# Node products moved beside the search for places, row statistics and normalised rows on ScalarE, two sorts per mixing tile

**Profile.** One profiled execution on the slowest core, in us unless ns is written; L12 is line 12 of the kernel. 1 busy time (PEld: TensorE's weight loads), 2 busy tenths in 40 slices (PEclk: granted clock), 3 DMA queues, 4 the chain that ended last, 5 costly groups with the idle time before them and its releaser, 6 DMA issues. The chain is left out here.

```text
span 2311.7 us, 41203 instructions
## 1 busy us (share of the span) xinstructions
PE 1987.4 (86%) x12158; PEld 1683.2 (73%) x12159; DVE 1393.0 (60%) x3030; ACT 604.6 (26%) x1984; POOL 944.5 (41%) x839
## 2 busy tenths in 40 slices
PE   6499899979888888872499999994989579999997
PEld 3397799856666666652499999992556579999997
DVE  8967755268888888877533333334854555555453
ACT  0032333322222222222133333332423211111111
POOL 0233322067777777740234444430111134444443
PEclk9899999979999999995599999997989589999999
DMA  7911000033232323232612222217100712122211
GB/s 218 159 42 34 30 22 23 9 81 62 51 60 51 60 51 59 51 21 91 195 30 34 36 35 35 36 26 248 47 0 1 208 24 34 31 35 32 35 31 18
DMA packets 210521, 135.45 MB, mean 59 GB/s; under 512 B 140732, under 2 KB 190101, under 8 KB 210326
## 3 DMA queue, kind: packets, MB, share of 16 engines
q1 hardware_dynamic: 160320, 81.68, 14.0%
q0 software_dynamic: 40576, 52.03, 13.5%
q10 hardware_dynamic: 9558, 0.90, 0.3%
HBM read 91.31 MB, written 45.09 MB: 59 GB/s over the span
## 5 line engine op out<-in xcount | busy, mean ns | idle before, releaser
L1067 POOL DMA_INDIRECT D_hg<-table,D_pay x440 | 415.3, 944 | 139.0 <-issue 117.6
L1163 PE MATMUL bank<-D_val,D_hot 128*125 128x325 f32 x880 | 282.8, 444 | 5.4 <-issue 3.1
L1831 PEld LDWEIGHTS bank<-E_xT,E_w 128*128 128x128 f32 x2240 | 260.8, 193 | 2.8
L1831 PE MATMUL bank<-E_xT,E_w 128*128 128x128 f32 x2240 | 261.1, 276 | 0.0
L1117 DVE TENSOR_TENSOR G_agg<-G_agg,bank 125x325 f32 x440 | 215.3, 489 | 38.8 <-DVE G_agg L1117 23.3
L591 POOL DMA_INDIRECT slots<-A_sorted,A_dest_i x104 | 103.3, 994 | 310.4 <-DVE A_sorted L319 281.5
L1652 POOL DMA_INDIRECT out_dram<-E_y,M_place x56 | 133.7, 2388 | 224.5 <-DVE E_sel L1665 206.7
L1711 PEld LDWEIGHTS bank<-E_xT,E_w 128*128 128x128 f32 x1792 | 210.3, 193 | 2.8
L1652 POOL DMA_INDIRECT sums<-E_y,M_place x56 | 119.7, 2138 | 222.6 <-DVE E_sel L1665 170.2
L1711 PE MATMUL bank<-E_xT,E_w 128*128 128x128 f32 x1792 | 210.5, 276 | 0.0
L1724 PE MATMUL bank<-M_w_out,E_hT 128*128 x896 | 202.8, 379 | 1.2 <-DVE E_y L1750 1.2
(11 more groups left out here) (392 smaller groups left out, 3281.6 us busy)
## 6 DMA issues: line engine op xcount, KB each, us to landing
W_w_in<-in_L_ffn_w_T SPq DMA_DIRECT2D x32, 341.0 KB
W_w_in<-in_L_ffn_W_T SPq DMA_DIRECT2D x16, 512.0 KB
M_w_out<-in_L_ffn_W_T SPq DMA_DIRECT2D x8, 1024.0 KB
slots<-A_work SPq DMA_DIRECT2D x8, 935.0 KB, 10.2
D_pay<-slots SPq DMA_DIRECT2D x110, 68.0 KB, 2.1
D_hg<-table,D_pay POOLq DMA_INDIRECT x440, 2.5
A_pay<-in_edge_attr SPq DMA_DIRECT2D x16, 400.0 KB, 5.7
xn_rows<-R_xn SPq DMA_DIRECT2D x10, 560.0 KB
```

Of the source, the lines that this page charges most:

```text
L1067: gp.indirect_dma_start(hg[:, b, j, :], None, g["table"], bass.IndirectOffsetOnAxis(ap=pay[:, b, j, AT + 1:PAY].bitcast(I32), axis=0)).the ...
L1163: pe.matmul(bank[4 + j][0:P, 0:VW], hot[:, b % VR, j, :], val[:, b % VR, j, :], start=True, stop=True).then_inc(s_main, 1)
L1831: pe.matmul(out, w13[:, b, c, part, m * 128:(m + 1) * 128], xT[:, b, c, :], start=c == 0, stop=c == 1)
```

**Starting point.**

| | before |
|---|---|
| time, median of 3 runs | 2308.87 us (2308.07 to 2310.31) |
| profiled execution: its own time / its span | 2313.41 / 2311.7 us |
| PE busy (weight loads) | 1987.4 us, 86% (1683.2 us) |
| DVE / ACT / POOL busy | 1393.0 / 604.6 / 944.5 us |
| mean granted TensorE clock | 0.933 |
| stage A, first work to last on x | 0 to 463.7 us |

**Task.**

```python
xn = layernorm(x)                                  # 3125 x 256, no gain
table = [xn @ W, (xn @ W) @ Wl.T or Wr.T]          # 72 columns per node, gathered per edge later
qkv = xn @ w_qkv + b_qkv                           # attention over features: softmax(k.T v) per head,
x1 = xn + q @ softmax(k.T @ v * scale)             # folded into one 256x256 matrix by xn.T @ xn
x = x + x1 + gelu(layernorm(x1) * g + b @ w_fc1 + b_fc1) @ w_fc2 + b_fc2
# and beside it: the 53,125 edges (32 attributes, source, target) are sorted by their source's tile
# of 125 nodes and written to DRAM as "slots", which the edge aggregation reads
```

**Patch.**

1. The one-hot is laid out with the tile number innermost, and a part of `find_places` multiplies in one operation over 2000 elements, not in four over 500. The counting products go through two banks in turn, which frees banks 1, 2, 3 and 6 for the node products. The buffer for the products is no longer part of `work`.
2. One of three 3328-element passes on the way to the scatter's targets goes to POOL.
3. The row statistics (25 `BATCH_NORM_STATS2` of DVE) and the 25 normalised rows are made by ACT: a Copy of each tile with a running sum, a Square with a running sum, an Identity with scale and bias.
4. Node products of two tiles follow each of the sorts 4 to 13, one tile each of 14 to 16, two tiles sort 17. The fold begins after 18 sorts, not 38; each mixing tile has two sorts; the MLP has 32, in 16 tiles.
5. The fold's weights lie behind the one-hot's first part and are loaded earlier.

```diff
@@ sort_buffers, find_places, part_places
-        onehot=half[:, 0:T * EC].rearrange("p (w c) -> p w c", w=T),
+        onehot=half[:, 0:T * EC].rearrange("p (c w) -> p c w", w=T),
-    for i in range(GC):
-        o = v.tensor_tensor(k["found"][...][:, :, i, :], k["onehot"][:, :, cols]...[:, :, i, :], bank[1 + q]..., ALU.mult)
-    o.then_inc(k["s_found"], 1)
+    v.tensor_tensor(k["found"]..., k["onehot"][:, cols, :]..., at.unsqueeze(2).broadcast_to(wide), ALU.mult
+                    ).then_inc(k["s_found"], 1)          # at = bank[4 + q % 2]
@@ gpsimd
+            step_heights(gp, k)                          # step = step * diff, 104 x 3328
             gp.wait_ge(s_filled, 16 * FILLS)
@@ front
-    BODY_AT, FOLD_AT, ATTEND_AT, MLP_AT = 12, 38, 42, 68
+    BODY_AT, FOLD_AT, ATTEND_AT, MLP_AT = 4, 18, 22, 72
+    BODY = [list(range(2 * n, 2 * n + 2)) for n in range(10)] + [[20], [21], [22], [23, 24]]
@@ vector
-            layer_stats(v, g["x"], stats, g["mv"], g["rstd"], s_ln, s_var)
...
             def attend(t, b):
-                sort_step(t + ATTEND_AT + 2, b)
+                sort_step(t * 2 + ATTEND_AT + 2, 0)
                 if inside(t - 1, T):
                     row_stats(t - 1)
+                sort_step(t * 2 + ATTEND_AT + 3, 1)
                 v.wait_ge(s_b_mm, t + 1)
@@ tensor
+            part_places(pe, k, 0, bank)
+            part_places(pe, k, 1, bank)
             sort_group(pe, k, ps_sort, 0, 0)
             sort_group(pe, k, ps_sort, 1, 1)
             pe.wait_ge(k["s_dest"], 1)
             pe.transpose(bank[7][:, 64:64 + GN], k["dest"][:, :], ...).then_inc(k["s_dest_turned"], 1)
...
+            for n in range(2, FOLD_AT):
+                sort_group(pe, k, ps_sort, n, n % 2)
+                if n % 2 and n // 2 + 2 < XP:
+                    part_places(pe, k, n // 2 + 2, bank)
...
+                if n >= BODY_AT:
+                    for t in BODY[n - BODY_AT]:
+                        node_products(t)
+                        if t:
+                            table_rows_of(t - 1)
@@ tensor, attend
-                sort_group(pe, k, ps_sort, t + ATTEND_AT, b)
+                sort_group(pe, k, ps_sort, t * 2 + ATTEND_AT, 0)
                 pe.wait_ge(s_b_xT, t + 1)
...
+                sort_group(pe, k, ps_sort, t * 2 + (ATTEND_AT + 1), 1)
@@ scalar
-            for n in range(BODY_AT):
-                evict_group(act, k, ps_sort, s_scat, n, n % 2)
+            act.wait_ge(s_filled, 16 * FILLS)
+            act.wait_ge(s_x, 16)
+            for t in range(T):
+                cp = act.activation(x1[:, t, 0:D], g["x"][:, t, :], ACT.Copy, accum_out=total[:, t:t + 1])
...
+            evict_group(act, k, ps_sort, s_scat, 0, 0)
+            evict_group(act, k, ps_sort, s_scat, 1, 1)
+            for t in range(T):
+                cp = act.activation(x1[:, t, 0:D], g["x"][:, t, :], ACT.Square, bias=less_mean[:, t:t + 1],
+                                    accum_out=g["rstd"][:, t:t + 1])
...
+            evict_group(act, k, ps_sort, s_scat, 2, 0)
+            evict_group(act, k, ps_sort, s_scat, 3, 1)
+            act.wait_ge(s_var, 1)
+            act.activation(g["rstd"][:, :], g["rstd"][:, :], ACT.Sqrt).then_inc(s_root, 1)
+            act.wait_ge(s_shift, 1)
+            for t in range(4):
+                normalise(t)
+            for n in range(BODY_AT, FOLD_AT):
                 evict_group(act, k, ps_sort, s_scat, n, n % 2)
+                for t in BODY[n - BODY_AT]:
+                    turned(t)
+                    if t:
+                        store_rows(t - 1)
+                    if t + 4 < T:
+                        normalise(t + 4)
```

More of the change, by code:

```diff
@@ L57 @@
 DUMP = 128 * GB
+PLACE_BANK = 4
 HALF = 1.5 * 2 ** 23
@@ L165, in close_stats, with sort_buffers @@
     v.reciprocal(rstd[:, :], rstd[:, :]).then_inc(ready, 1)
-def sort_buffers(st, flat, work):
+def sort_buffers(st, flat):
     half = flat.bitcast(BF16)
     f = dict(
-        onehot=half[:, 0:T * EC].rearrange("p (w c) -> p w c", w=T),
+        onehot=half[:, 0:T * EC].rearrange("p (c w) -> p c w", w=T),
         spread=half[0:GN, T * EC:2 * T * EC][:, 0:XP * XG * T].rearrange("p (g w) -> p g w", w=T),
         step=flat[0:GN, 6600:6600 + 128 * (T + 1)].rearrange("p (k w) -> p k w", k=128),
-        found=work[:, 2000:2000 + XG * GC * T].rearrange("p (c w) -> p c w", w=T),
+        found=st.sb("found_at", [128, XG * GC, T]),
         before_bf=st.sb("before_bf", [128, 128], BF16), ones_bf=st.sb("ones_bf", [128, 128], BF16),
@@ L270, in group_tables, with block_steps, step_heights, block_targets @@
     v.wait_ge(s, 17)
-def block_targets(v, k, lane_no, small):
-    s, sign = k["s_table"], k["sign"]
+def block_steps(v, k, lane_no):
     wide = [GN, 128, T + 1]
     v.tensor_tensor(k["step"], lane_no[0:GN, :].unsqueeze(2).broadcast_to(wide), k["bst"][:, :].unsqueeze(1).broadcast_to(wide),
-                    ALU.is_ge).then_inc(s, 1)
+                    ALU.is_ge).then_inc(k["s_step"], 1)
+def step_heights(gp, k):
+    gp.wait_ge(k["s_step"], 1)
+    gp.tensor_tensor(k["step"], k["step"], k["diff"][:, :].unsqueeze(1).broadcast_to([GN, 128, T + 1]), ALU.mult
+                     ).then_inc(k["s_step"], 1)
+def block_targets(v, k, lane_no):
+    s, sign = k["s_table"], k["sign"]
     v.tensor_scalar(k["dest_at"][:, :], lane_no[0:GN, :], sign[:, 1:2], sign[:, 3:4], ALU.mult, ALU.add).then_inc(s, 1)
+    v.wait_ge(k["s_step"], 2)
+    v.tensor_reduce(k["dest"][:, :], k["step"], AXX, ALU.add).then_inc(s, 1)
     v.wait_ge(s, 19)
[L281 to L284, removed]
     v.tensor_tensor(k["dest"][:, :], k["dest"][:, :], k["dest_at"][:, :], ALU.add).then_inc(k["s_dest"], 1)
@@ L293, in find_places @@
     many = (g1 - g0) * GC
+    at = bank[PLACE_BANK + q % 2][:, 0:(g1 - g0) * T].rearrange("p (g w) -> p g w", w=T)
     v.wait_ge(k["s_places"], q + 1)
-    for i in range(GC):
-        o = v.tensor_tensor(k["found"][:, 0:many, :].rearrange("p (g i) w -> p g i w", i=GC)[:, :, i, :],
-                            k["onehot"][:, :, cols].rearrange("p w (g i) -> p g i w", i=GC)[:, :, i, :],
-                            bank[1 + q][:, 0:(g1 - g0) * T].rearrange("p (g w) -> p g w", w=T), ALU.mult)
-    o.then_inc(k["s_found"], 1)
+    v.tensor_tensor(k["found"][:, 0:many, :].rearrange("p (g i) w -> p g i w", i=GC),
+                    k["onehot"][:, cols, :].rearrange("p (g i) w -> p g i w", i=GC),
+                    at.unsqueeze(2).broadcast_to(wide), ALU.mult).then_inc(k["s_found"], 1)
     v.wait_ge(k["s_found"], 2 * q + 1)
@@ L319, in whole_rows, with group_products @@
     v.tensor_copy(col.bitcast(I32), col).then_inc(k["s_whole"], 1)
-def group_products(pe, k, before, ones, small, bank):
+def group_products(pe, k, ones, small):
     for w in range(T):
@@ L333, in group_products, with part_places @@
     pe.matmul(small[1][0:GN, T:2 * T], ones[0:GN, 0:GN], k["tot"][:, :], start=True, stop=True).then_inc(k["s_chained"], 1)
[L334 to L342, removed]
+def part_places(pe, k, q, bank):
+    g0, g1 = q * XG, min(q * XG + XG, GN)
+    at = bank[PLACE_BANK + q % 2][:, 0:(g1 - g0) * T]
+    if q > 1:
+        pe.wait_ge(k["s_found"], 2 * q - 3)
+    for i in range(GC):
+        pe.matmul(at, k["before_bf"][:, :],
+                  k["onehot"][:, g0 * GC:g1 * GC, :].rearrange("p (g i) w -> p g i w", i=GC)[:, :, i, :],
+                  start=i == 0, stop=False)
+    pe.wait_ge(k["s_spread"], q + 1)
+    pe.matmul(at, k["ones_bf"][0:GN, :], k["spread"][:, g0:g1, :], start=False, stop=True).then_inc(k["s_places"], 1)
 def sort_group(pe, k, out, n, b):
@@ L396, in build @@
         front(nc, a, g)
+        g["time"] = sb("time", [P, T, HD + 1])
         with Stage(nc, "W0") as weights:
@@ L451, in front @@
         work = st.sb("work", [128, T * (D + 1)])
-        k = sort_buffers(st, flat, work)
+        k = sort_buffers(st, flat)
         k["place_count"] = 0
@@ L459, in front @@
         past = st.sb("past", [T - 1, ET])
-        part_of = over_buffer(flat)
+        part_of = over_buffer(flat[:, 0:6600])
+        part_behind = over_buffer(flat[:, 6600:T * EC])
         w72 = st.sb("w72", [128, KC, TAB + NH])
@@ L464, in front @@
         stats = st.sb("stats", [P, T, 6])
+        total, less_mean = st.sb("total", [P, T]), st.sb("less_mean", [P, T])
         xn = st.sb("xn", [P, 2, D])
@@ L468, in front @@
         tab = st.sb("tab", [P, 2, TAB + NH])
-        wkv = part_of(KC, 2 * D)
-        bkv = part_of(1, 2 * D)[0:1, 0, :]
-        wqT = part_of(KC, D)
+        wkv = part_behind(KC, 2 * D)
+        bkv = part_behind(1, 2 * D)[0:1, 0, :]
+        wqT = part_behind(KC, D)
         bq = st.sb("bq", [128, KC])
@@ L474, in front @@
         gram = part_of(KC, D + 1)
-        grow = part_of(1, D)[0:1, 0, :]
+        grow = part_behind(1, D)[0:1, 0, :]
         gwv = part_of(KC, D)
-        gwv_row = part_of(1, D)[0:1, 0, :]
-        logit = part_of(KC, HD)
+        gwv_row = part_behind(1, D)[0:1, 0, :]
```

(166 more changed lines are left out.)

6 lines of the change are left out of this document (3 added, 3 removed).

**Estimate beforehand.** The prediction took stage A to be bounded by x's late arrival at the start and the row buffers' round in mixing. Terms -39 (fold), +52 (mixing), -5 (MLP) gave 8 us more: 2315 us, range 2296 to 2332.

**Outcome.** Slower: a run takes 0.74% more time than it did.

| | before | after |
|---|---|---|
| time, median | 2309.59 us (4 runs, 2308.07 to 2312.43) | 2328.23 us (4 runs, 2326.57 to 2330.63) |
| ratio | | 1.0074, 95% interval 1.006 to 1.0087 |
| profiled execution: own time / span | 2313.41 / 2311.7 us | 2326.57 / 2324.5 us |
| first node product on PE | 115.9 us | 93.5 us |
| first mixing tile on PE | 206.2 us | 173.5 us |

The account below looks back on a forecast made before the run.

Parts of the forecast that it names:

- 52 us more: Mixing tiles in stage A: two sorts each make the row buffers' round about 4.4 us a tile, 110 us for 58.
- way to a faster kernel: Mixing tiles: buffer round hides behind DVE, 3.7 us a tile, 92 us for 58, kernel 2299 us; chance of faster 0.34.
- the fold 39 us earlier: Start of stage A: node products moved beside the search start near 89 us, end near 146 us; fold begins 39 us earlier.
- The 121 GB/s that the forecast took for the load of x: Start of stage A: 3.2 MB of x, behind the fill ending near 28 us, land near 54 us.
- DVE's wait for the scatter targets: Start of stage A: DVE, which went on at 52.7 us before, goes on near 69 us, as targets are transposed behind sort 1.
- 5 us less: MLP of stage A: four sorts fewer make it 5 us shorter.

**Why the prediction was right, and which of its terms were off.**

The forecast was a slower kernel, 2315 us in a range of 2296 to 2332 us, and it gave slower a chance of 0.50; 2328.2 us were measured. Its sum was: fold of the attention 39 us earlier, mixing 52 us longer, MLP 5 us shorter, in all 8 us more. In the traces the next stage starts 13.8 us later, and the medians lie 18.6 us apart. So the direction and the mechanism came as forecast, but at even odds for the direction that took some luck, and the loss was about twice the forecast one, near the upper end of the range. The sum is a small difference of large terms: the start brought 6.3 us less than forecast and the MLP 2.2 us less, and the mixing cost 2.7 us less.

**The main cause.** The change moves the node products into the hole on PE, and pays with the sorts that stood there: 20 are put off, and each of the 25 mixing tiles gets a second one (24 more in that stretch, where one already stood behind the last tile). There a further sort costs about 2 us (49.3 us for 24), not its 1.16 us of PE. From the first mixing tile to the first MLP tile the kernel took 65.6 us before and 114.9 us after, 49.3 us more, and the mixing had come only 32.7 us earlier. So 49.3 us were lost, and 32.7 us from the earlier start and 2.8 us from the MLP gained: 13.8 us more. Two sorts per mixing tile alone, put into the kernel before, made that stretch 117.4 us long and the whole kernel 40.7 us slower.

**The mixing, "52 us more".** Right in mechanism and nearly in size. A mixing tile went from 2.42 us to 4.40 us (from the transposes of the first two tiles, which are made together, to those of the last, in 23 steps). The forecast had 2.32 us and 4.4 us. The two row buffers go round once in a tile, and 32 of the 50 evictions waited for a scatter's landing. With four row buffers a tile took 3.90 us, this stretch 102.3 us, and the kernel 2313.2 us. So 12.6 of the 49.3 us are the round of the buffers. The other 36.7 us stay: 24 sorts take 28 us of PE by themselves, and for the last 9 us no run tells PE from DVE, which with four buffers were busy for 90.4 and 91.5 of 97 us. The forecast's way to a faster kernel was a round that hides behind DVE's 3.7 us a tile. With four buffers the round was hidden, but a tile took 3.90 us, and as the start was late too, the kernel was not faster than before.

**The start, "the fold 39 us earlier".** The node products began at 93.5 us, not at 89 us, and ended at 154.1 us, not at 146 us: the fold began 30.5 us earlier (184.6 us before). As the fold itself took 2.2 us less, which the forecast had not counted on, the mixing came 32.7 us earlier. This is the term that was mis-sized most. The start was late because x landed at 57.5 us, not near 54 us, and ACT loaded a table for 1.3 us in front of the sums, so that DVE, which waits there for the scatter targets, went on at 72.6 us and not near 69 us. The 121 GB/s that the forecast took for the load of x held to 47 us; from 52 to 57 us other loads shared the DMA engines (share 0.98), and whether they delayed its last part was not tested. The products then ran for 60.6 us, not 57 us: the granted clock was 0.57 from 92 to 96 us, and before the second tile ACT waited 3.9 us for a scatter's landing. ACT's squares for the row statistics took 12.3 us, as an activation with a bias column takes 0.49 us a tile and not the 0.40 us of a plain copy. The Trainium skill, "ScalarE: Activation LUTs", section "What ACT_TABLE_LOAD costs", gives 186 ns plus 0.833 ns a column for immediate operands and 93 ns more for each operand that is a column: 0.40 and 0.49 us for 256 columns. By that rule, the trace agrees. Each tile's running sum is read out by an instruction of 0.19 us of its own: it begins 0.1 us before the activation's end, and the next activation 0.1 us before its end.

That the late x was at the root, as the forecast said, was shown: with x loaded ahead of the zero fill of the slots, the products began at 76.4 us and the kernel took 2313.0 us. The forecast also led its path through DVE's wait for the scatter targets (16 us in it, 18.6 us measured). That wait is not what sets the start: with the evictions of the first two sorts put ahead of ACT's row sums it fell to 0.5 us, one of 18.4 us for the squares came up behind it, and the kernel took 2327.1 us, no measurable gain.

**The MLP, "5 us less".** It was 2.8 us for four sorts fewer. What was wrong is the price of a sort beside an MLP tile: 0.58 us, not about 1.2 us, since one of the two stands where PE otherwise waits 0.9 us for ACT. A tile took 6.66 us without sorts and 7.82 us with two.

**A cost that was not forecast, and was hidden.** The one-hot's new layout makes PE's group counts slower, 274 ns a weight load instead of 194 ns, and DVE waited 4.2 us for them at 27.6 us. It lies ahead of the 18.6 us wait, so it should have cost nothing here; no run takes it away. The same layout took the multiplication in a part of `find_places` from 3.68 to 2.23 us.

With x loaded early and four row buffers together the kernel took 2295.5 us against 2313.7 us before, 0.75% faster. So the idea of filling the hole was sound, and two conditions were missing: data that is there when the hole opens, and a place for the sorts where their buffers have time to go round.

**What to carry to other kernels.**

When work is moved into a hole that other work had half filled, price what is put out of it at the place where it lands: the same sort cost 0.58 us beside an MLP tile, 1.16 us beside a node tile and 2 us as the second of a mixing tile. Count, for a ring of buffers, the whole round (fill, fix, issue, landing) against the period that the new schedule gives each buffer, and count the slow landings too: the round was 4.2 us with the usual landing of 2.4 us and 5.7 us with one of 4.2 us. A long wait on the critical engine is worth its length only if no second wait stands behind it: look for the second before you move the first.

**What the runs showed of the hardware.**

- The load of x to 125 partitions ran at 121 GB/s with the DMA engines 34% busy, while the fill from 128 partitions ran at 415 GB/s with all of them busy. The Trainium skill, "DMA: Bandwidth & Descriptors", section "Why a DMA increments its semaphore by 16 and not by 1", says that a transfer uses the largest number of engines up to 16 that divides the slowest dimension of both its sides. For 125 that is 5 of 16, 31%, and the trace agrees.
- A bf16 weight load of 104 columns took 194 ns with columns 8 bytes apart and 274 ns with 200 bytes between them; a bf16 matmul of 500 columns took 1017 ns with its columns 832 bytes apart and 617 ns with them side by side in runs of 25.
- The multiplication of 104 x 3328 f32 took 3.62 us on DVE and 6.59 us on POOL; one DVE operation beside it (a cast of 128 x 80) shows 2.35 us, against 0.20 us before, and ends at 44.6 us, just behind POOL's at 44.4 us; the other two beside it were no slower than before.
- Most scatters of 128 rows of 680 bytes landed 2.4 us after their issue, but some took 4.2 us, as the one issued at 185.5 us, in a stretch in which nearly all that moved were these scatters.
